# A two-feed-forward, one-attention block in float32: the first stage written out chunk by chunk, with work moved between engines and the first maxima spread over chunks 8 to 16

## The chip, the cores and the metric

One core of a Trainium2 chip runs the whole kernel in one launch. The metric is device microseconds of that core; lower is better.

## The reference, cut to what matters

The input x is 4 x 2048 tokens of 256 features, all float32. Three residual blocks follow each other:

```python
x = x + 0.5 * ffn(layernorm(x))        # first stage, part one
x = x + attn(layernorm(x))             # projections in the first stage, attention in the heads
x = x + 0.5 * ffn(layernorm(x))        # last stage
# ffn:  xr, xk = mixes of x and the token before it, weighted by mu_r, mu_k
#       sigmoid(xr @ W_r.T) * (relu(xk @ W_k.T)**2 @ W_v.T)
# attn: q, k, v = x @ qkv_w.T + qkv_b; q, k rotated: q*cos + rotate_half(q)*sin
#       softmax(q @ k.T / 4) @ v per head (16 heads of 16), then x @ proj_w.T + proj_b
```

## The kernel before, in words

**Engines and order.** Each engine (TensorE or PE, VectorE or DVE, ScalarE or ACT, GpSimd or POOL, and SyncE or SP, which issues the transfers) runs its own list of instructions in the order in which it is written. Semaphores alone tie the lists together, so a wait blocks everything behind it on its engine. There is no planner.

**First stage.** The 8192 tokens go through in 16 chunks of 512. `ffn_steps` (L286) writes out steps 0 and 1, runs three turns of a hardware loop of four steps, and writes out the rest. In step c, PE does: the k product of chunk c (`product_k` L920, matmuls L930), the transposes of the normalised chunk c+1 (`next_transpose` L973, L866), the r product (`product_r` L936, L873), then for chunk c-1 the transposes of its second normalisation and the q, k and v projections (`project_qkv` L947, matmuls L963 and L873), and at last the value product of chunk c (`value` L978, L873).

DVE does in step c: statistics for chunk c+2 (`statistics` L663), the token mix for c+1 (`mix` L682), the normalisation of c+2 (`normalise` L674, L678), the rotation of q and k of chunk c-1 (`rotate` L738: cosine products L751, then the sine products are subtracted and added, L756 and L758), the bias of the values (`v_bias` L762, L768), the gated sum of chunk c (`combine` L706: gate L714, residual L717), and the statistics and the normalisation of chunk c for the attention. ACT evacuates PSUM, applies relu, square and tanh, adds the q and k bias while it copies PSUM to the SBUF tile `qkpre` (L575), and rounds the rotated q, k to their high half (`high_halves` L578, L583). POOL computes the inverse root (`inverse_root` L425: eps is added on L427, the power is L429), the sine products from `qkpre` (L439) and the low halves, rot minus high (L446). SP stores v (L336) and the halves of q and k (L344) to DRAM.

**Maxima.** Attention subtracts each query's maximum score, so a separate pass forms all scores of a head ahead of time: 32 pairs of score blocks per head, each pair two matmuls (L902) and one DVE reduction over 128 x 1024 (L727). For head 0, 26 pairs are put into steps 14 to 16 (`EARLY_STEP` L76, `EARLY_PAIRS` L77, `first_max` L914, `first_maxima` L732). Six pairs of head 0 and 16 of head 1 follow the stage, and only then the first scores (L1038). Head n forms the second half of head n+1's maxima and the first half of head n+2's (`max_units` L55).

**Heads.** 64 heads (4 batches, 16 heads) of 16 steps each: scores L1038, exponentials on ACT L635, the product with the values L1053, maxima. `load_head` (L347) brings q, k and the values of head n+3 from DRAM in one go once head n-1 is done; the values (L356) go as rows of 16 floats. The negated maxima (L815) become a shift by two small POOL operations (L469, L471), one transpose (L1026), one ACT copy (L605) and two stores into the q slot (L363), in step `shift_step` (L80), three steps after the last maximum.

**Last stage.** The second feed-forward, with the same functions, from L1122, L845 and L640.

Of the kernel before, what the change touches and what calls it, by code (L numbers as in the profile page):

```python
# [18 lines left out]

F32 = mybir.dt.float32  # L20
# [30 lines left out]
HALF_UNITS = UNITS // 2  # L51
# [3 lines left out]
def max_units(n, step):  # L55

    todo = [(1, u) for u in range(HALF_UNITS, UNITS)] + [(2, u) for u in range(HALF_UNITS)]
# [18 lines left out]
EARLY_STEP = CHUNKS - 2  # L76
EARLY_PAIRS = 8 + 10 + 8  # L77


def shift_step(n):  # L80

    return max_done(n) + 3
# [29 lines left out]
def macaron(nc, x, wqkv_t, bqk, bv2, wp_t, pb, wr_t, wk_t, wv_t, mu, cos, sin, ident, out):  # L112
# [8 lines left out]
    with ctx:  # L121
# [17 lines left out]
        eps = sb("eps", [P, CT])  # L139
# [6 lines left out]
        xn = sb("xn", [P, CT, DIM])  # L146
        xnT = sb("xnT", [P, 2, KO, 1 + CHUNK])
        xk = sb("xk", [P, 2, KO, CHUNK])
        xr_even = sb("xr_even", [P, KO, CHUNK])
# [15 lines left out]
        q_slot, k_slot = [sb("q_slot0", [P, SEQ])], [sb("k_slot0", [P, SEQ])]  # L165
# [3 lines left out]
        xn2 = sb("xn2", [P, CT, DIM], F32, early)  # L169
        x2T = sb("x2T", [P, KO, CHUNK], F32, early)  # L170
# [5 lines left out]
        high = sb("high", [P, 4, CHUNK], F32, early)  # L176
        vout = sb("vout", [P, CT, DIM], F32, early)
# [3 lines left out]
        for b in range(1, BATCH):  # L181
# [17 lines left out]
        class Ffn:  # L199
            def __init__(self, n):  # L200
# [3 lines left out]
                self.rstd = sem(f"rstd{n}")  # L204
                self.xn = sem(f"xn{n}")
# [23 lines left out]
        bn_a, stats_a, veps_a, rstd_a, xn_a = (sem(n) for n in ("bn_a", "stats_a", "veps_a", "rstd_a", "xn_a"))  # L229
# [10 lines left out]
        qk_st, v_st = sem("qk_st"), sem("v_st")  # L240
        QK_ST, V_ST = 2 * PARTS * 16, 16


        LOADS = 9
        ONES_LD, SHIFT_LD = 2 * 16, 2 * 16
        head_ld = [sem(f"head_ld{b}") for b in range(BATCH)]
        pad_s = sem("pad_s")
# [34 lines left out]
        def at(i, j):  # L282

            return BCHUNKS * i + j, i + j // BCHUNKS, j % BCHUNKS

        def ffn_steps(eng, step, tail):  # L286

            step(0, 0)
            step(0, 1)
            with eng.Fori(0, CHUNKS // BCHUNKS - 1) as i:  # L290
                for j in range(2, 2 + BCHUNKS):
                    step(i, j)
            for j in range(2, 4 + tail):
                step(CHUNKS // BCHUNKS - 1, j)

        def inner(i, j):

            return not isinstance(i, int)

        def has(i, j, d):  # L300
            return inner(i, j) or 0 <= BCHUNKS * i + j + d < CHUNKS

        def carries_maxima(i, j):
            return not inner(i, j) and BCHUNKS * i + j >= EARLY_STEP

# [13 lines left out]
        def _(sp):  # L319
# [13 lines left out]
            def store_v(i, j):  # L333
                c, b, q = at(i, j)
                sp.wait_ge(vout_s, 2 * c + 2)
                sp.dma_start(v_chunks[:, bass.ds(CT * c, CT), :], vout[:, :, :]).then_inc(v_st, 16)  # L336

            def store_qk(i, j):
                c, b, q = at(i, j)
                sp.wait_ge(high_s, c + 1)  # L340
                sp.wait_ge(low_s, c + 1)
                for a in range(2):
                    for part, of in ((0, high[:, 2 * a:2 * a + 2, :]), (1, rot[:, a, :, :])):
                        sp.dma_start(qk_scr[b, a, part, :, :, q * CHUNK:(q + 1) * CHUNK].rearrange("r p n -> p r n"),  # L344
                                     of).then_inc(qk_st, 16)

            def load_head(h, b):  # L347
# [3 lines left out]
                for half in (0, TILE):  # L351
# [4 lines left out]
                sp.dma_start(vsl[:, b, :, 0:HD],  # L356
                             v_scr[b * SEQ:(b + 1) * SEQ, bass.ds(h * HD, HD)].rearrange("(k p) d -> p k d", p=P)
                             ).then_inc(head_ld[b], 16)
# [820 lines left out]
```

## Time and profile before

| what | us |
|---|---|
| median of 3 runs | 3564.64 (3559.85 to 3567.16) |
| the profiled execution | 3538.91 |
| its span, first to last instruction | 3537.1 |
| first stage, until the first score matmul | 574.74 |
| 64 heads, first score to last score | 574.74 to 3349.1 |
| one head in the middle | 43.35 |
| last stage | some 188 |

The profile names a group of instructions by line and engine, with `out<-in` and the shape. A timeline row gives start, duration, engine, line, operation and, in brackets, how long the engine had been idle before it and what released it. A row of stretches gives start:end, length, then the busy microseconds (and instructions) of PE, PEld (weight loads), DVE, ACT and POOL, the granted TensorE clock as a share of 2.4 GHz, the DMA share and GB/s.

### The profile page before, as it was taken

How to read it: one execution, taken by the hardware profiler on the slowest of the kernel's cores; microseconds unless marked ns; L12 is line 12 of the kernel's file. 1: busy time of each engine (PE TensorE's matmuls, PEld its weight loads, DVE VectorE, ACT ScalarE, POOL GpSimd, SP SyncE). 2: the span in 40 equal slices, each digit the busy share in tenths (PEclk: the TensorE clock that was granted, in tenths of full speed). 3: DMA queues.
4: the chain of work that ended last, by engine and by line, in shares of the span. 5: the costliest groups of instructions: out<-in, count | busy, mean ns of one | idle time of the engine just before them, and what ended most of it. 6: DMA issues, size and time to landing. Idle time of an engine off the chain costs nothing.

```text
span 3537.1 us, 50813 instructions
## 1 busy us (share of the span) xinstructions
PE 3387.7 (96%) x19008; PEld 1491.6 (42%) x19008; DVE 3005.0 (85%) x3296; ACT 2415.6 (68%) x4657; POOL 596.9 (17%) x570
## 2 busy tenths in 40 slices
PE   7888677999999999999999999999999999999899
PEld 5555432333333333333333333333333333333377
DVE  7888677888888888888888888888888888888387
ACT  3333214777777777777777777777777777777733
POOL 3454430111111111111111111111111111111110
PEclk9999887999999999999999999999999999999999
DMA  5222212111111111111111111111111111110011
GB/s 181 88 87 88 104 62 90 40 41 42 42 43 42 43 40 43 41 41 42 41 42 40 40 40 41 40 40 40 40 40 40 40 40 41 42 42 18 1 45 51
DMA packets 196001, 177.42 MB, mean 50 GB/s; under 512 B 136512, under 2 KB 166464, under 8 KB 183232
## 3 DMA queue, kind: packets, MB, share of 16 engines
q1 hardware_dynamic: 194672, 173.56, 15.6%
q8 instruction: 142, 2.33, 0.3%
q10 hardware_dynamic: 1104, 0.85, 0.1%
q14 instruction: 83, 0.68, 0.1%
HBM read 121.84 MB, written 50.33 MB: 49 GB/s over the span
## 4 chain that ended last, share of the span: by engine, by line
PE 90%; DVE 6%; issue 1%; DMA 1%; POOL 1%; ACT 1%; SPq 0%; DVEq 0%; POOLq 0%; ACTq 0%
PE ps L1038 32%; PE ps L1053 29%; PE ps L902 15%; PE ps L873 5%; PE ps L963 3%; PE ps L1066 2%; PE ps L930 2%; DVE xres L717 2%; PE ps L866 1%; DMA vsl<-v_scr 1%; DVE mx L727 1%; PE ps L1060 1%; DVE gate L714 1%; DVE rot L758 0%; DVE bn L666 0%
## 5 line engine op out<-in xcount | busy, mean ns | idle before, releaser
L727 DVE TENSOR_REDUCE mx<-ps 128x1 f32<-128x1024 f32 x2048 | 2408.9, 1217 | 361.4 <-PE ps L902 359.0
L635 ACT ACTIVATE probs<-ps 128x512 f32<-128x512 f32 x4096 | 2114.6, 603 | 497.1 <-PE ps L1038 491.6
L1038 PE MATMUL ps<-q_slot,k_slot 50*128 50x512 f32 x4096 | 1506.8, 449 | 9.5 <-ACT probs L635 9.1
L902 PE MATMUL ps<-k_slot,q_slot 48*128 48x512 f32 x4096 | 1242.9, 449 | 56.6 <-DMA vsl<-v_scr 29.6
L1038 PEld LDWEIGHTS ps<-q_slot,k_slot 50*128 50x128 f32 x4096 | 680.3, 185 | 1227.0 <-ACT probs L635 1110.8
L1053 PE MATMUL ps<-probs,vsl 128*32 128x512 f32 x8192 | 1091.9, 605 | 0.7 <-ACT probs L635 0.7
L902 PEld LDWEIGHTS ps<-k_slot,q_slot 48*128 48x128 f32 x4096 | 516.5, 186 | 135.9 <-DVE mx L727 61.1
L477 POOL TENSOR_TENSOR rowsum<-oT,minus_one 128x16 f32<-128x16 f32 x64 | 186.5, 2914 | 1340.9 <-DVE oT L822 1340.9
L1053 PEld LDWEIGHTS ps<-probs,vsl 128*32 128x32 f32 x8192 | 161.2, 108 | 251.0 <-ACT probs L635 170.6
L494 POOL TENSOR_TENSOR xres<-y_sb,xres 128x256 f32<-128x256 f32 x64 | 47.2, 737 | 767.4 <-ACT y_sb L615 767.4
L963 PE MATMUL ps<-x2T,w_qkv 128*128 128x512 f32 x256 | 141.6, 703 | 0.7 <-ACT x2T L568 0.7
L866 PE MATMUL ps<-idf,xn 128*128 128x128 f32 x384 | 63.9, 321 | 69.2 <-DVE xn L678 69.2
L575 ACT ACTIVATE qkpre<-ps,b_qk 128x512 f32<-128x512 f32 x64 | 44.0, 687 | 120.7 <-PE ps L963 120.6
L439 POOL TENSOR_TENSOR prod<-qkpre,sin_t 128x512 f32<-128x512 f32 x64 | 104.8, 1659 | 109.2 <-ACT qkpre L575 109.2
L930 PE MATMUL ps<-xk,w_k 128*128 128x512 f32 x256 | 117.5, 602 | 5.1 <-DVE xr_even L702 5.1
L545 ACT ACTIVATE relu<-ps 128x512 f32<-128x512 f32 x64 | 38.1, 596 | 121.5 <-PE ps L930 121.5
L873 PE MATMUL ps<-w_v,kact 128*128 128x256 f32 x512 | 116.6, 380 | 0.5 <-ACT y_sb L615 0.5
L873 PEld LDWEIGHTS ps<-w_v,kact 128*128 128x128 f32 x512 | 96.9, 190 | 14.8 <-issue 1.0
L583 ACT ACTIVATE high<-rot 128x2048 fp32r<-128x2048 f32 x16 | 30.6, 1911 | 105.7 <-DVE rot L758 105.7
L717 DVE SCALAR_TENSOR_TENSOR xres<-gate,xres 128x512 f32 (+1 forms) x64 | 97.5, 1523 | 5.2 <-DVE gate L714 3.9
L866 PEld LDWEIGHTS ps<-idf,xn 128*128 128x128 f32 x384 | 54.2, 167 | 91.5 <-DVE xn L678 65.9
L751 DVE TENSOR_TENSOR rot<-qkpre,cos_t 128x512 f32<-128x512 f32 x64 | 76.3, 1233 | 17.7 <-ACT qkpre L575 17.2
(57 smaller groups left out, 1515.1 us busy)
## 6 DMA issues: line engine op xcount, KB each, us to landing
q_slot<-qk_scr SPq DMA_DIRECT2D x128, 256.0 KB
k_slot<-qk_scr SPq DMA_DIRECT2D x128, 256.0 KB
qk_scr<-high SPq DMA_DIRECT2D x32, 512.0 KB, 4.2
qk_scr<-rot SPq DMA_DIRECT2D x32, 512.0 KB, 4.9
q_slot<-qk_scr SPq DMA_DIRECT2D x128, 128.0 KB
k_slot<-qk_scr SPq DMA_DIRECT2D x128, 128.0 KB
v_scr<-vout SPq DMA_DIRECT2D x16, 512.0 KB, 2.9
vsl<-v_scr SPq DMA_DIRECT2D x64, 128.0 KB
```

What stands on the lines that cost most here:

```text
L439: last = nc.gpsimd.tensor_tensor(prod[:, a, half, :], qkpre[:, a, 1 - half, :], sin_t[:, span], ALU.mult)
L477: nc.gpsimd.tensor_tensor(rowsum[:, :], oT[:, :, HD], minus_one[:, :], ALU.pow).then_inc(rs_s, 1)
L635: nc.scalar.activation(probs[:, s % 2, j, :], bank(("score", n, s, j)), ACT.Exp, scale=SCALE).then_inc(exps, 1)
L717: nc.vector.scalar_tensor_tensor(out=xs, in0=g, scalar=0.25, in1=xs, op0=ALU.mult, op1=ALU.add).then_inc(f.out, 1)
L727: nc.vector.tensor_reduce(mx[:, b % 2, pair // 2, pair % 2:pair % 2 + 1], m_ps[:, k:k + 2, :].rearrange("p a n -> p (a n)"), AX.X, ALU.max ...
L866: last = nc.tensor.transpose(to[:, ko, t * P:(t + 1) * P], src[:, t, ko * P:(ko + 1) * P], idf[:, :])
L873: last = nc.tensor.matmul(to[:, t // 2, (t % 2) * DIM:(t % 2 + 1) * DIM], lhsT[:, ko, t * P:(t + 1) * P], w[:, ko, cols], start=ko == 0, s ...
L902: return nc.tensor.matmul(m_ps[:, kc % 2 if early else kc, :], q_slot[b][rows, qb * P:(qb + 1) * P].bitcast(F32R), k_slot[b][rows, kc * 51 ...
L930: last = nc.tensor.matmul(k_ps[:, mo, :], w_k[:, ko, mo * P:(mo + 1) * P], xk[:, par, ko, :], start=ko == 0, stop=ko == KO - 1)
L963: last = nc.tensor.matmul(k_ps[:, u % 2, :], w_qkv[:, ko, u * P:(u + 1) * P], x2T[:, ko, :], start=ko == 0, stop=ko == KO - 1)
L1038: nc.tensor.matmul(bank(("score", n, s, j)), k_slot[b][rows, s * P:(s + 1) * P].bitcast(F32R), q_slot[b][rows, j * 512:(j + 1) * 512].bitc ...
L1053: last = nc.tensor.matmul(o_ps[VCOLS * j:VCOLS * (j + 1), :], vsl[:, n % BATCH, s, :], probs[:, s % 2, j, :], start=s == 0, stop=s == KB - 1)
```

## The change

All first and last stage steps are written out; no hardware loop is left. In the first stage:

- the second operand of normalisation (minus mean times inverse root) is formed by one small DVE and one small POOL operation, and both normalisations move from DVE to ACT (from chunk 2 on for the feed-forward's, for all chunks for the attention's); eps moves from POOL to DVE;
- the low halves move from POOL to DVE, one step later (after the next step's first statistics); the high halves are made in two parts, for q and for k, with separate store semaphores;
- the rotation is done for q and k apart, with four instead of two sums on DVE; the cosine products read `qkpre` in SBUF, as before;
- the values are evacuated by ACT without bias; POOL adds the bias to the loaded values of each head (`bias_values`), and the product with the values waits for it;
- on ACT the square comes after both gates and the first half of the q, k evacuation;
- 42 pairs of maxima (32 of head 0, 10 of head 1) go into steps 8 to 16, four per step and ten in the last; the head then does 44 units of head n+1 and 20 of head n+2, and the shift follows two steps after the last maximum instead of three;
- head 0's q, k load is issued in step 7, its values in four parts in steps 8 to 11, batch 1's in step 15, the others after the stage; in the heads the values of head n+2 are loaded on their own, after the shift store of head n+1.

```diff
-HALF_UNITS = UNITS // 2
+AHEAD_UNITS = 20
-EARLY_STEP = CHUNKS - 2
-EARLY_PAIRS = 8 + 10 + 8
+EARLY_STEP = CHUNKS // 2
+EARLY_PAIRS = PAIRS + AHEAD_UNITS // 2
-    return max_done(n) + 3
+    return max_done(n) + 2
...
             def step1(c):            # SP
+                if c >= 2:
+                    store_low(c - 2)
+                if c == EARLY_STEP - 1:
+                    sp.wait_ge(pad_s, 3)
+                    first_load(0)
+                if EARLY_STEP <= c < EARLY_STEP + 4:
+                    load_values(0, c - EARLY_STEP, 4)
+                if c == CHUNKS - 1:
+                    sp.wait_ge(f1.rps, 2 * CHUNKS)
+                    first_load(1)
+                if c == CHUNKS:
+                    store_shift(0, 0)
+                if c >= 1:
+                    store_v(c - 1)
+                    store_high(c - 1)
...
+            def bias_values(n):      # POOL, in head n - 1
+                pool.wait_ge(v_ld[b], 16 * (h + (4 if b == 0 else 1)))
+                nc.gpsimd.tensor_tensor(v, v, b_v[...].to_broadcast([P, KB, HD]), ALU.add).then_inc(v_biased, 1)
...
+            def step1(c):            # ACT
+                    relu_k(f1, c)
+                    evacuate_T(f1, c + 1)
+                if c == CHUNKS:
+                    copy_shift(0, t_ps[:, 0, :])
+                    normalise(c - 1, 1, xn2, nmr_a, tps_a, xn_a)
+                    ffn_r(f1, c, 0)
+                    evacuate_x2T(c - 1)
+                    ffn_r(f1, c, 1)
+                    evacuate_qk(c - 1, 0)
+                    square_k(f1, c)
+                    evacuate_qk(c - 1, 1)
+                    normalise(c + 2, 0, xn, f1.nmr, f1.tps, f1.xn)
+                    high_halves(c - 1, 0)
+                    evacuate_v(c - 1)
+                    high_halves(c - 1, 1)
...
+            def rotate(c):           # DVE
+                    dve.wait_ge(lo_st, HALF_ST * c)
+                for a in range(2):
+                    for half in range(2):
+                        dve.wait_ge(qev, 4 * c + u + 1)
+                        nc.vector.tensor_tensor(rot[:, a, half, :], qkpre[:, a, half, :], cos_t[:, span], ALU.mult)
+                    early_maximum(c + 1, 1)
+                for a in range(2):
+                    dve.wait_ge(prod_s, 2 * c + 1 + a)
+                    nc.vector.tensor_tensor(rot[:, a, 0, :], rot[:, a, 0, :], prod[:, a, 0, :], ALU.subtract)
+                    nc.vector.tensor_tensor(rot[:, a, 1, :], rot[:, a, 1, :], prod[:, a, 1, :], ALU.add)
+                early_maximum(c + 1, 1)
...
+            def step1(c):
+                    statistics(c + 2, 0, f1.bn, f1.stats, f1.veps, f1.nmr)
+                    low_halves(c - 2)
+                    mix(f1, c + 1)
+                    rotate(c - 1)
+                    combine(f1, c)
+                    statistics(c, 1, bn_a, stats_a, veps_a, nmr_a)
+                    early_maximum(c, 1)
...
+            def next_transpose(f, c): # PE
+                if f is f1 and c > EARLY_STEP + 1:
+                    pe.wait_ge(mxd, 4 * (c - 1 - EARLY_STEP))
...
+                    transpose_x2(c - 1)
+                    project_qk(c - 1, 0)
+                    early_max(c, 1)
+                    project_qk(c - 1, 1)
+                    early_max(c, 1)
+                    project_v(c - 1)
+                    value(f1, c, True)
+                early_max(c, 1)
...
+            ffn_steps(step1, 1)
+            early_max(CHUNKS, 3)
```

## Rows read from the trace of the kernel before

**Rows 1.** The page, parts 1 and 2: busy time, and granted clock by slice.
```profile
PE 3387.7 (96%) x19008; PEld 1491.6 (42%) x19008; DVE 3005.0 (85%) x3296; ACT 2415.6 (68%) x4657; POOL 596.9 (17%) x570
...
PEclk9999887999999999999999999999999999999999
```

**Rows 2.** Busy time by stretch: chunk steps 2 to 13, 14, 15, 16 on, heads.
```profile
53.72:409.90 356.18, 302.24 (x1057) 196.95 (x1056) 299.46 (x553) 122.50 (x180) 179.43 (x108) 0.90 0.24 89
409.90:467.52 57.62, 33.70 (x105) 18.54 (x103) 30.73 (x42) 11.90 (x16) 11.91 (x7) 0.73 0.23 76
467.52:501.40 33.88, 29.66 (x102) 16.64 (x100) 28.43 (x36) 8.82 (x14) 11.15 (x7) 0.95 0.21 78
501.40:574.74 73.34, 36.76 (x104) 16.10 (x105) 52.04 (x59) 6.60 (x9) 16.74 (x11) 0.65 0.32 107
617.35:660.70 43.35, 43.35 (x265) 17.06 (x265) 38.38 (x35) 34.08 (x67) 5.38 (x6) 1.00 0.14 41
3287.00:3302.00 15.00, 12.49 (x70) 3.68 (x70) 0.00 (x0) 12.35 (x25) 0.42 (x2) 1.00 0.01 3
```

**Rows 3.** Timeline of step 12, all engines.
```profile
353.06 4.94 POOL L446 TENSOR_TENSOR rot<-rot,high 128x2048 fp32r<-128x2048 f32 x1 [4.57 <-ACT high L583]
...
354.36 4.20 DVE L717 SCALAR_TENSOR_TENSOR xres<-gate,xres 128x512 f32 x1 [0.15 <-DVE gate L714]
...
361.92 1.38 DVE L678 TENSOR_SCALAR xn<-xres,mv,rstd 128x256 f32 x4 [1.50 <-POOL rstd L429]
...
363.35 1.97 PE L866 MATMUL ps<-idf,xn 128*128 128x128 f32 x8 [4.44 <-DVE xn L678]
...
365.15 9.30 PE L963 MATMUL ps<-x2T,w_qkv 128*128 128x512 f32 x16
...
371.64 2.94 POOL L439 TENSOR_TENSOR prod<-qkpre,sin_t 128x512 f32<-128x512 f32 x2 [4.33 <-ACT qkpre L575]
371.66 5.91 DVE L751 TENSOR_TENSOR rot<-qkpre,cos_t 128x512 f32<-128x512 f32 x4 [1.03 <-ACT qkpre L575]
```

**Rows 4.** Timeline of PE in step 1.
```profile
30.11 3.60 PE L930 MATMUL ps<-xk,w_k 128*128 128x512 f32 x8
...
38.19 1.09 PE L866 MATMUL ps<-idf,xn 128*128 128x128 f32 x8 [0.16 <-DVE xn L678]
...
39.62 7.35 PE L963 MATMUL ps<-x2T,w_qkv 128*128 128x512 f32 x16 [0.34 <-ACT x2T L568]
...
53.72 3.60 PE L930 MATMUL ps<-xk,w_k 128*128 128x512 f32 x8
```

**Rows 5.** Groups by line, 60 to 420 us: line, count, busy us, mean ns.
```profile
L575 ACT ACTIVATE qkpre<-ps,b_qk 128x512 f32<-128x512 f32 x48 | 33.0, 687 | 70.7 <-PE ps L963 70.7
...
L678 DVE TENSOR_SCALAR xn<-xres,mv,rstd 128x256 f32 (+1 forms) x96 | 33.1, 407 | 18.0 <-POOL rstd L429 18.0
...
L768 DVE TENSOR_TENSOR vout<-ps,b_v 128x512 f32<-128x512 f32 x24 | 15.4, 681 | 0.0
...
L758 DVE TENSOR_TENSOR rot<-rot,prod 128x1024 f32<-128x1024 f32 x12 | 14.6, 1218 | 0.0
```

**Rows 6.** Groups by line and form, whole run: ACT's 128x256 copy and the maxima.
```profile
L615 ACT ACTIVATE y_sb<-ps 128x256 f32<-128x256 f32 x64 | 24.6, 384 | 74.5 <-PE ps L1066 74.5
...
L727 DVE TENSOR_REDUCE mx<-ps 128x1 f32<-128x1024 f32 x2048 | 2408.9, 1217 | 361.4 <-PE ps L902 359.0
```

**Rows 7.** The page, part 6: KB each, us from issue to landing.
```profile
qk_scr<-rot SPq DMA_DIRECT2D x32, 512.0 KB, 4.9
```

**Rows 8.** Timeline where the loads are waited for.
```profile
447.20 0.80 PE L902 MATMUL ps<-k_slot,q_slot 48*128 48x512 f32 x2 [18.68 <-DMA vsl<-v_scr]
...
558.16 18.19 DVE L727 TENSOR_REDUCE mx<-ps 128x1 f32<-128x1024 f32 x16 [12.79 <-PE ps L902]
```

**Rows 9.** Timeline of SP in one head.
```profile
1037.96 1.34 SPq L363 DMA_DIRECT2D q_slot<-shiftT  x2
1053.32 0.64 SPq L352 DMA_DIRECT2D q_slot<-qk_scr  x1
```

More of the change, by code:

```diff
@@ L18 @@
 from contextlib import ExitStack
+from itertools import cycle
 F32 = mybir.dt.float32
@@ L50 @@
 SCALE = float(HD) ** -0.5
[L51 removed]
+AHEAD_UNITS = 20
 def max_units(n, step):
[L57 removed]
+    todo = [(1, u) for u in range(AHEAD_UNITS, UNITS)] + [(2, u) for u in range(AHEAD_UNITS)]
     if isinstance(n, int):
@@ L279, in macaron, with ffn_steps, has, next_of @@
         W_LD_1, W_LD, W_LD_A = 16 * len(FIRST_LOADS), 16 * len(FFN_LOADS), 16 * len(ATTN_LOADS)
[L282 to L304, printed above, removed]
+        def ffn_steps(step, tail):
+            for c in range(CHUNKS + tail):
+                step(c)
+        def has(c):
+            return 0 <= c < CHUNKS
+        def next_of(numbers, count):
+            return [next(numbers) for _ in range(count)]
+        def carries_maxima(c):
+            return EARLY_STEP <= c <= CHUNKS
         def head_steps(step):
@@ L562, in qk_evacuate, with ffn_r, normalise @@
-            def qk_evacuate(i, j):
-                c, b, q = at(i, j)
+            def ffn_r(f, c, m):
+                act.wait_ge(f.rps, 2 * c + 1 + m)
+                if c:
+                    act.wait_ge(f.out, 2 * c - 1 + m)
+                nc.scalar.activation(gate[:, 2 * m:2 * m + 2, :].rearrange("p a d -> p (a d)"), r_ps[:, m, :],
+                                     ACT.Tanh, scale=0.5).then_inc(f.gate, 1)
+            def normalise(c, w, to, s_nmr, s_free, s_xn):
+                act.wait_ge(s_nmr, c + 1)
+                if c:
+                    act.wait_ge(s_free, 2 * c)
+                for t in range(CT):
+                    last = nc.scalar.activation(to[:, t, :], xres[:, CT * c + t, :], ACT.Identity,
+                                                scale=rstd[:, w, t:t + 1], bias=nmr[:, w, t:t + 1])
+                last.then_inc(s_xn, 1)
@@ new lines, in low_halves, with open_ffn @@
+            def low_halves(c):
+                dve.wait_ge(high_s, 2 * c + 2)
+                whole = rot[:, :, :, :].rearrange("p a f n -> p (a f) n")
+                nc.vector.tensor_tensor(whole.bitcast(F32R), whole, high[:, :, :], ALU.subtract).then_inc(low_s, 1)
+            def open_ffn(f, landed):
+                for c in range(2):
+                    if landed:
+                        dve.wait_ge(landed[c], 16)
+                    statistics(c, 0, f.bn, f.stats, f.veps, f.nmr if landed else None)
+                    if c:
+                        if landed:
+                            dve.wait_ge(w_ld_1, W_LD_1)
+                        mix(f, 0)
+                        dve.wait_ge(f.tps, KO)
+                    normalise(c, 0, xn, f.rstd, f.xn)
@@ L912, in _ @@
-            first_pairs = iter(range(EARLY_PAIRS))
-            def first_max(i, j):
-                if carries_maxima(i, j):
-                    pair = next(first_pairs)
-                    max_pair(landed(0, 0), 0, 2 * pair)
-            def product_k(f, i, j, first_stage):
-                c, b, q = at(i, j)
-                par = q % 2
+                return nc.tensor.matmul(m_ps[:, kc % 2 if PAIRS * n + u // 2 < EARLY_PAIRS else kc, :],
+                                        q_slot[n % BATCH][rows, qb * P:(qb + 1) * P].bitcast(F32R),
+                                        k_slot[n % BATCH][rows, kc * 512:(kc + 1) * 512].bitcast(F32R), start=True, stop=True)
@@ new lines, in max_pair, with early_max, product_k @@
+            def max_pair(n, u):
+                max_pair_free(n, u)
+                max_unit(n, u)
+                max_unit(n, u + 1).then_inc(mps, 1)
+            early_pairs = iter(range(EARLY_PAIRS))
+            def early_max(c, count):
+                for k in next_of(early_pairs, count if carries_maxima(c) else 0):
+                    if k and k < PAIRS:
+                        pe.wait_ge(f1.xnT, 2 * min(c + 2, CHUNKS))
+                    max_pair(k // PAIRS, 2 * (k % PAIRS))
+            def product_k(f, c, first_stage):
+                par = c % 2
```

621 lines of the change are left out of this document (284 added, 337 removed).

## The prediction

> **What bounds the kernel now.** I read the page first: PE is busy 96% of the span and its granted clock falls below 0.9 only in slices 5 to 7 [rows 1]. So the heads look full, and the loose time lies in the first stage. The busy times by stretch confirm it. A head takes 43.35 us with PE busy in all of it at clock 1.00, DVE in 38.4, ACT in 34.1, POOL in 5.4 [rows 2]. The first stage lasts until 574.74 us, and in it no engine is full: twelve steps (2 to 13) take 356.18 us, 29.68 each, with PE busy 302, DVE 299 and a clock of 0.90; step 14 takes 57.6, step 15 33.9, and the rest up to the first score 73.3 [rows 2].
>
> The timeline of step 12 shows why 29.68. PE waits 4.44 us for the second normalisation (DVE), then runs the transposes in 1.97 and the q, k projection in 9.30 [rows 3]; in step 1, after a wait of 0.16, the same two took 1.09 and 7.35 [rows 4]. So a long wait is followed by slow matmuls: the reader should compare these two pairs of durations, the slow pair ran partly at the lower of the clock's two levels, 1.2 instead of 2.4 GHz. The normalisation is late because DVE's residual sum took 4.20 where a 128x512 operation takes 0.68 [rows 3, 5]; it ended just as POOL's 4.94 us subtraction ended (353.06 to 358.00) [rows 3]. PE and DVE thus take turns, and POOL stops DVE inside its turn. The waits for loads come on top: 18.68 us in step 14, where the first maxima wait for head 0's load, whose values go last; 12.79 on DVE before the second head's maxima; then 16 reductions in a row, 18.19 us [rows 8].
>
> **What a step costs after the change.** PE first, since nothing is removed from it. Step 1 of the old trace runs from 30.11 to 53.72 with only 0.16 and 0.34 us of waits ahead of two blocks: 23.6 us for one full set of products [rows 4]. That is the floor.
>
> DVE next. It is busy 299.46/12 = 24.95 per step [rows 2]. Out go both normalisations (33.1/12 = 2.76), the value bias (15.4/12 = 1.28) [rows 5] and the residual's stop of 3.5, since POOL's long subtraction is gone. In come the low halves, 128x2048, twice a 128x1024 sum of 1.22 [rows 5], so 2.44, and two tiny operations per statistics, 0.3. Sum: 20.15. The four sums on 128x512 cost what the two on 128x1024 did. The cosine products read the SBUF copy before as after, so against this kernel that part is no change: their four still take 5.91 beside the sine products [rows 3], and this is inside the 24.95.
>
> A new wait stands ahead of the rotation: the low halves, now made at the start of the step, must have landed. Landing takes 4.9 us [rows 7] plus some 1 for two issues, and the token mix behind which it hides takes 4.0 (an estimate from rows 5: one sum of 1.22 and four 128x512 operations of 0.68), so DVE waits 1.9. Behind this wait stand the cosine products, the residual and the next statistics; PE waits for those. Waiting for the fourth evacuated block and the last sine product adds some 1.5. DVE's ring is then 23.6 us, as long as PE's. I take **24.0** for steps 2 to 7 (0.4 for handing over between them). Bounds: 23.6, and 27.1 if the stop of 3.5 returns on another operation.
>
> Here the Trainium skill speaks against the change. First the row: the four cosine products took 5.91 us while POOL multiplied sines, 1.47 each, against 0.6 each if a 128x512 sum takes half of 1.22 [rows 3, 5]. The sum above carries it. The Trainium skill's page "SBUF — State Buffer", section "Who interferes with whom", says that a DVE operation with two SBUF inputs and a GpSimd operation exclude each other, the second waiting for the whole of the first; the rows agree with it, and by it the low halves and the four separate sums can be stopped too. That case is rival (a) below.
>
> ACT receives eight 128x256 operations. Each costs between the 128x256 copy, 0.38, and the biased 128x512 form, 0.69 [rows 5, 6]; the copy has the size, so I take 0.47, 3.8 per step (3.0 to 5.5). With 122.5/12 = 10.2 of before [rows 2] and 1.2 for the values it stays under 16 of 24, so PE's blocks cover it. On the path, the attention's normalisation now goes from statistics through POOL to ACT; it must be done when PE ends its k, transpose and r blocks, 7.9 us after the step's start (30.11 to 38.19, less the wait of 0.16 [rows 4]). In the old step 358.56 (the residual's end) to 361.92 (the normalisation's start), 3.36, held statistics and 1.50 of POOL [rows 3]. So: second residual 1.5 (two operations of 0.68), statistics 2.0, POOL 1.5 (its eps sum goes, a product of the same size comes), ACT 1.9: 6.9, hidden with 1.0 to spare, and up to 0.9 of it is used at the upper bound of ACT.
>
> **Steps 8 to 15** carry four pairs of maxima each: 4 x 1.22 = 4.87 on DVE [rows 6], which brings its ring to 28.0; PE gets 4 x 0.43 = 1.7 (two 512-column matmuls at full clock, an estimate). There is one pair of banks, shared with the transposes, so each pair waits for the reduction before it and the next transposes for the fourth. I take **28.5**. Bounds: 25.3 (PE's 23.6 + 1.7) and 32 (28.5 + 3.5). Head 0's load is issued in step 7, one step ahead of the first maxima, the values in quarters over four steps, so the 18.68 us are gone; uncovered they would come back once, at most.
>
> **Step 16 and what follows it**: last residual, statistics, reduction 5.3; two more pairs one by one 3.8; shift transpose, two pairs around the older low halves 4; transposes and copy 1.5; q, k products with two pairs between 8.7; the last cosine products, two pairs and four sums 6; high halves, value copies and low halves 5; three pairs one by one at 1.22 + 0.5 each. Together some 39 (the same terms, 0.5 for each evacuation between); I take **38**, as the third pair is only issued, not reduced, when scores start. Bounds 32 and 50 (each hand-over 1 us longer). The head's first product with values waits for the last store and POOL's bias; both end about when the first exponentials do.
>
> **The start**: the square now stands behind both gates, so step 0's value product starts some 2 us later, and step 2 starts at 56.0 instead of 53.7.
>
> Old: first score at 574.7. New: 56.0 + 6 x 24.0 + 8 x 28.5 + 38 = 466.0. Gain **108.7**.
>
> **The heads.** Six pairs more are left to them, three steps of head 62. Steps without maxima there run 25 exponentials in 15.0 us [rows 2], 2.4 each four, beside 43.35/16 = 2.71 of a full step, so 0 to 1; at most 6 x 1.22 = 7.3. POOL's bias per head, an eighth of the 4.94 that POOL took for 128x2048 [rows 3], 0.6, and at most that whole 4.94, lies in POOL's 38 idle us [rows 2]. The shift comes two steps (5.2 us) later: old store issue 1037.96, new 1043.2, over at 1044.5; the next head's loads are issued at 1053.32, when this head ends [rows 9], and its first scores stand one step (2.7) earlier, so 6 us are left for landing. The values' load, some 19 us (taken from the 18.68 of [rows 8]), moves behind it and holds SP's queue until about 10 us into the next head, and the next q, k loads go behind that, still 15 us ahead of the next shift store. Cost 0. The last stage loses a POOL operation per chunk and its loop addresses, gains a tiny DVE one: 0, within 3. Unrolled code: the heads already run so; 0.
>
> The profiled execution (3538.91) becomes 3430.2. The median shown is 25.7 above it, so the forecast for the median is 3564.64 - 108.7 = **3456**.
>
> **Rivals.** (a) *The lock bites more often.* POOL's sines now overlap the sums of q, and its power the low halves; if one stop like the 3.5 of L717 falls into every step, steps take 27.5 and 32: +21 + 28, 3505. For it: DVE's ring is as long as PE's. Against: the order on DVE leaves statistics, which POOL did not delay, beside the power.
>
> (b) *The ring is set by stores and hand-overs, not by the two engines*, so steps stay at 29.7 and only the load waits, the stretched clock in 14 and the reductions after the stage (18.2) go: 18.7 + 12.8 + 18.2 + about 7, 3508. For it: no engine was above 85% in steps 2 to 13. Against: the 4.2 us stop and the slow matmuls are plainly seen.
>
> (c) *Slower: the shift lands late in every head.* Place: SP's queue, where the value load of 19 us now precedes the next q, k load. It decides from 108.7/63 = 1.73 us per head. If the shift waited for one value load's remainder, say 5.2 us in each head, 62 x 5.2 = 322: 3778. Against: some 15 us between the queue's end and the store.
>
> (d) *The clock stays up and the waits vanish*: steps at 23.6 and 26, tail 34: -2 - 20 - 4, 3430.
>
> **How the numbers follow.** Forecast 0.58, (a) 0.19, (b) 0.08, (c) 0.05, (d) 0.10. The range 3422 to 3508 takes in the forecast with its bounds, (d) and most of (a). 0.2%, 7 us, is what a measurement of this kernel can tell: faster 0.94 (all but (c) and 0.01), same 0.01, slower 0.05.
>
> **What would show it.** Right: q, k products back near 7.3 us per step, no POOL subtraction of 4.9, residual sums of 0.7, steps near 24 and 28.5, first score near 466, heads of 43.35. Wrong: DVE operations of 2 us or more beside POOL's sines in each step (a); idle time ahead of L751 ended by a store, over 3 us (b); heads above 45 with PE waiting for the shift's stores (c).

## The result, and the profile after

The median fell from 3565.71 us (3559.85 to 3567.16, 4 runs) to 3437.80 (3422.78 to 3442.84, 4 runs): ratio 0.9637, 95% interval 0.9604 to 0.9671. The forecast was 3456 with a range of 3422 to 3508. The profiled execution after took 3441.45, its span is 3439.3. The first score stands at 456.5 instead of 574.7; the forecast said 466.0.

The page of the kernel after, busy times and granted clock by slice, to be read beside [rows 1]:

```profile
PE 3371.3 (98%) x19008; PEld 1480.9 (43%) x19008; DVE 2936.5 (85%) x3272; ACT 2490.5 (72%) x4825; POOL 583.4 (17%) x601
...
PEclk9999989999999999999999999999999999999799
```

The dip of the clock in slices 5 to 7 has shrunk to one slice, but there is a new one near the end (7 in slice 38). Both have a place below.

Busy time by stretch of the kernel after (columns as in [rows 2]): steps 2 to 7, step 8, steps 9 to 15, step 16 to the first score, a middle head, and 43.35 us of the last head.

```profile
55.89:193.83 137.94, 135.89 (x530) 92.07 (x528) 120.85 (x259) 90.14 (x157) 69.10 (x48) 1.00 0.34 122
193.83:226.97 33.14, 27.07 (x98) 17.00 (x96) 22.57 (x47) 16.25 (x28) 9.63 (x8) 0.90 0.38 133
226.97:415.80 188.83, 176.92 (x661) 109.46 (x660) 160.82 (x298) 99.92 (x172) 75.19 (x52) 0.99 0.28 99
415.80:456.51 40.71, 21.94 (x68) 11.29 (x67) 27.92 (x38) 9.68 (x16) 8.13 (x8) 0.74 0.36 132
1000.00:1043.35 43.35, 43.35 (x267) 17.02 (x271) 38.38 (x35) 34.08 (x68) 6.08 (x7) 1.00 0.14 43
...
3187.55:3230.90 43.35, 40.97 (x130) 11.45 (x126) 5.92 (x27) 21.81 (x43) 7.00 (x6) 0.50 0.00 1
```

Six steps of 22.99 us now have PE busy 135.89 of 137.94 at clock 1.00; before, twelve steps of 29.68 had it busy for 85% at 0.90. Step 8 is 33.1, steps 9 to 15 are 26.98 each. A middle head takes 43.35, as before. In the last head the clock was 0.50.

The timeline of step 6 after, all engines, answers to [rows 3]:

```profile
147.85 3.60 PE L975 MATMUL ps<-xk,w_k 128*128 128x512 f32 x8
...
149.19 0.69 DVE L776 SCALAR_TENSOR_TENSOR xres<-gate,xres 128x512 f32<-128x512 f32 x1
...
152.10 1.01 POOL L446 TENSOR_TENSOR rstd<-veps,minus_half 128x4 f32<-128x4 f32 x1 [6.74 <-DVE veps L734]
...
153.43 2.08 ACT L589 ACTIVATE xn<-xres,nmr,rstd 128x256 f32<-128x256 f32 x4 [0.37 <-POOL nmr L449]
...
153.94 2.28 DVE L826 TENSOR_TENSOR rot<-rot,high 128x2048 fp32r<-128x2048 f32 x1
154.11 2.98 POOL L446 TENSOR_TENSOR rstd<-veps,minus_half 128x4 f32<-128x4 f32 x1 [0.72 <-DVE veps L734]
...
155.56 0.86 PEld L917 LDWEIGHTS ps<-idf,xn 128*128 128x128 f32 x8 [0.18 <-ACT xn L589]
155.61 1.04 PE L917 MATMUL ps<-idf,xn 128*128 128x128 f32 x8
...
156.99 7.10 PE L1000 MATMUL ps<-x2T,w_qkv 128*128 128x512 f32 x16 [0.34 <-ACT x2T L598]
...
160.40 0.69 DVE L813 TENSOR_TENSOR rot<-qkpre,cos_t 128x512 f32<-128x512 f32 x1
...
161.47 6.89 POOL L459 TENSOR_TENSOR prod<-qkpre,sin_t 128x512 f32<-128x512 f32 x4 [3.85 <-ACT qkpre L606]
...
165.46 1.76 DVE L819 TENSOR_TENSOR rot<-rot,prod 128x512 f32<-128x512 f32 x1
```

Read it along the chain. The residual takes 0.69 where it took 4.20. The normalisation, now on ACT, ends at 155.51; PE's transposes start at 155.61, and their weights waited 0.18 for it. So 7.66 of the step's first 7.76 us are used, and the wait of 4.44 is gone, but by a hair. Transposes and q, k products take 1.04 and 7.10 instead of 1.97 and 9.30. Where DVE and POOL meet, one of them still stands: a power that takes 1.01 alone takes 2.98 beside the low halves, and a sum that takes 0.68 alone takes 1.76 beside the sines. None of these is what PE waits for.

Two waits that remain, from the timelines of steps 8 and 16 after (the rows of SP last as long as the issue was held):

```profile
193.98 7.20 SPq L336 DMA_DIRECT2D v_scr<-vout  x1
201.22 2.04 SPq L340 DMA_DIRECT2D qk_scr<-high  x2
203.31 3.04 SPq L340 DMA_DIRECT2D qk_scr<-rot  x2
...
212.82 2.33 DVE L813 TENSOR_TENSOR rot<-qkpre,cos_t 128x512 f32<-128x512 f32 x2 [6.47 <-DMA qk_scr<-rot]
...
423.63 0.80 PE L947 MATMUL ps<-k_slot,q_slot 48*128 48x512 f32 x2 [6.59 <-DMA k_slot<-qk_scr]
```

In step 8 a store of values whose issue took 0.36 in step 6 took 7.20: head 0's load, issued from 180.18 on, stands ahead of it in the queue. Behind it the low halves' store takes 3.04 to issue, and the cosine products wait 6.47 for its landing. In step 16 PE waits 6.59 for the second head's load ahead of that head's first maxima (before, DVE stood idle for 12.79 ahead of them [rows 8]).

**Where the gain of the profiles is.** First score 118.2 earlier; 64 heads 2794.9 instead of 2774.4, so 20.5 given back; last stage 187.9 against 188.0. That makes 97.8, and the two profiled executions differ by 97.46. The medians differ by 127.9, and the experiments with the last head below say why.

The 118.2 itself falls into two parts. Steps 2 to 13 took 356.2 before and take 305.9, a gain of 50.3, though six of them now carry maxima. From step 14 to the first score it was 164.8 and is 94.7, a gain of 70.1; step 2 starts 2.2 later. So more than half of the gain lies where head 0's load was waited for and the maxima stood together. That part is read from the two profiles alone: no run below puts the load and the maxima back.

### The profile page after: what moved, and what is told of

Its sections match the earlier page's. It is cut to its first block, busy times and chain, and to the rows that moved or that the text cites. A ratio compares the mean times of both kernels' runs of the same rounds, so it can differ in the third digit from the quotient of the medians.

```text
span 3439.3 us, 50295 instructions
## 1 busy us (share of the span) xinstructions
PE 3371.3 (98%) x19008; PEld 1480.9 (43%) x19008; DVE 2936.5 (85%) x3272; ACT 2490.5 (72%) x4825; POOL 583.4 (17%) x601
## 4 chain that ended last, share of the span: by engine, by line
PE 96%; DVE 1%; DMA 1%; ACT 1%; issue 1%; SPq 1%; POOL 0%; ACTq 0%; DVEq 0%
PE ps L1093 32%; PE ps L1110 30%; PE ps L947 16%; PE ps L924 7%; PE ps L975 3%; PE ps L1000 3%; PE ps L1123 2%; PE ps L917 1%; PE ps L1117 1%; DMA k_slot<-qk_scr 1%; PE ps L1062 0%; ACT probs L689 0%; DVE mx L784 0%; ACT x2T L598 0%; DMA qk_scr<-rot 0%
## 5 line engine op out<-in xcount | busy, mean ns | idle before, releaser
L481 POOL CAST shift<-negmax 128x16 fp32r<-128x16 f32 x64 | 12.7, 198 | 806.2 <-DVE negmax L791 806.2
L446 POOL TENSOR_TENSOR rstd<-veps,minus_half 128x4 f32<-128x4 f32 x48 | 73.1, 1524 | 299.5 <-DVE veps L734 299.5
L1000 PE MATMUL ps<-x2T,w_qkv 128*128 128x512 f32 x256 | 117.7, 607 | 4.8 <-ACT x2T L598 4.8
L722 DVE BATCH_NORM_STATS2 bn<-xres 128x6 f32<-128x256 f32 x192 | 67.2, 412 | 38.3 <-issue 37.6
L813 DVE TENSOR_TENSOR rot<-qkpre,cos_t 128x512 f32<-128x512 f32 x64 | 49.6, 778 | 56.5 <-ACT qkpre L606 49.7
L669 ACT ACTIVATE y_sb<-ps 128x256 f32<-128x256 f32 x64 | 24.7, 385 | 76.4 <-PE ps L1123 76.4
```

Of the source, the lines that this page charges most:

```text
L446: nc.gpsimd.tensor_tensor(rstd[:, w, :], veps[:, w, :], minus_half[:, :], ALU.pow).then_inc(s_rstd, 1)
L1000: last = nc.tensor.matmul(k_ps[:, u % 2, :], w_qkv[:, ko, u * P:(u + 1) * P], x2T[:, ko, :], start=ko == 0, stop=ko == KO - 1)
```

## The experiments

All eleven have the kernel after as their base, except for two on the kernel before (e8, e9). None leaves out work. This table has, from the profiled execution of each, the mean length of steps 2 to 7, step 8, the mean of steps 9 to 14 (of 9 to 13 for before, e8 and e9, where the load stretches step 14), the first score, the stretch from first to last score, and the time of the profiled execution.

| kernel | 2 to 7 | 8 | 9 to 14 | first score | scores | time |
|---|---|---|---|---|---|---|
| before | 29.8 | 29.9 | 29.5 | 574.7 | 2774.4 | 3538.91 |
| after | 22.99 | 33.1 | 26.97 | 456.5 | 2794.9 | 3441.45 |
| e1 cosines from PSUM | 23.6 | 34.1 | 26.99 | 459.7 | 2775.4 | 3425.19 |
| e2 low halves on POOL | 28.9 | 32.0 | 33.8 | 533.7 | 2796.2 | 3521.66 |
| e3 normalisation on DVE | 24.2 | 35.6 | 26.94 | 468.3 | 2794.2 | 3454.12 |
| e4 split load, late | 22.99 | 40.1 | 26.98 | 463.0 | 2782.1 | 3435.13 |
| e5 filler in the last heads | 22.99 | 32.8 | 26.97 | 455.2 | 2774.7 | 3419.93 |
| e6 split load, ahead | 22.99 | 25.4 | 26.98 | 448.6 | 2775.1 | 3414.25 |
| e7 e6 and fourth pair earlier | 22.99 | 25.9 | 26.30 | 444.4 | 2780.0 | 3417.40 |
| e8 before, low halves on DVE | 26.8 | 28.0 | 27.1 | 555.7 | 2775.6 | 3521.23 |
| e9 before, filler | 29.8 | 30.2 | 29.4 | 575.4 | 2774.3 | 3539.52 |
| e10 e7 and filler | 22.99 | 26.5 | 26.31 | 444.8 | 2773.8 | 3408.75 |
| e11 values copied on DVE | 24.06 | 33.7 | 29.02 | 477.2 | 2796.0 | 3465.80 |

In its first stage e5 is the kernel after, instruction for instruction; their first scores lie 1.3 apart, which shows the scatter between two executions. Of the kernels after, e5, e9 and e10 several executions were timed, of the other experiments one.

**e1, the cosine products from PSUM.** This undoes no part of the change, as the kernel before reads SBUF here too. It tests the copy. (PE's waits for DVE's read, added with it, are not shown.)

```diff
-nc.vector.tensor_tensor(rot[:, a, half, :], qkpre[:, a, half, :], cos_t[:, span], ALU.mult)
+nc.vector.scalar_tensor_tensor(out=rot[:, a, half, :], in0=k_ps[:, half, :], scalar=b_qk[:, u:u + 1],
+                               in1=cos_t[:, span], op0=ALU.add, op1=ALU.mult)
...
```

> Undo the title's part: the cosine products read q and k from PSUM (bias added in the same instruction), and PE may overwrite a bank only after DVE has read it. My theory (PE's list sets steps 2 to 7 at 22.99 us, DVE's ring is hidden, and no cosine product collides with the sines there any more): no gain in steps 2 to 7, a loss of 0.3 to 1 us per step as PE waits for DVE's product before the second half of the projection; steps 9 to 15 27.0 to 28; first score at 458 to 470 (456.5 now). Rival (the cosine products lose time to POOL's reads of SBUF): cosine products shorter beside the sines, steps 9 to 15 about 1 us shorter, first score near 448.

```profile
138.61 3.67 PE L1002 MATMUL ps<-x2T,w_qkv 128*128 128x512 f32 x8 [0.29 <-DVE rot L813]
```

Reading the SBUF copy is worth 0.6 us per step in steps 2 to 7 and 3.2 us at the first score: with the products from PSUM, PE also waits for DVE's read before it may write the block again, as in the line above from step 5. The rival fell, as steps 9 to 14 did not move. In the kernel after the cosine products took 0.69 beside the sines; there it was POOL that stood, 1.75 per sine product against 1.27 in e1. The time as a whole is lower than after's for another reason: first to last score took 2775.4.

**e2, the low halves back on POOL**, right after the sine products.

```diff
-                if has(c - 2):
-                    low_halves(c - 2)        # DVE
+                    low_halves(c - 1)        # POOL, behind sine_products(c - 1)
```

> Undo one part: the low halves go back to POOL, right behind the sine products as before the change. My theory (POOL's 4.9 us subtraction stops DVE's residual sum and delays the inverse root): residual sums of 4 us again, steps 2 to 7 at 25.5 (22.99 now), steps 9 to 15 at 29.5 (26.97 now), first score near 490. Rival (PE's floor and the earlier normalisation alone carry the gain): steps as now, first score near 456.

The mechanism held and the size was far off (28.9 and 33.8 per step for the expected 25.5 and 29.5): the first score goes to 533.7, 77 us later. The timeline of step 4, POOL, DVE's residual and PE:

```profile
113.83 4.52 POOL L465 TENSOR_TENSOR rot<-rot,high 128x2048 fp32r<-128x2048 f32 x1 [3.64 <-ACT high L627]
113.91 5.00 DVE L782 SCALAR_TENSOR_TENSOR xres<-gate,xres 128x512 f32<-128x512 f32 x1
...
124.57 1.97 PE L915 MATMUL ps<-idf,xn 128*128 128x128 f32 x8 [3.96 <-ACT xn L595]
126.47 8.98 PE L998 MATMUL ps<-x2T,w_qkv 128*128 128x512 f32 x16
```

The residual, started 0.08 after POOL's operation, ended 0.56 after it: it stood for the whole of POOL's 4.52. The normalisation is then 3.96 late for PE, and PE's next two blocks take 0.93 and 1.88 longer than in step 6 of the kernel after, at a granted clock of 0.90 in the stretch instead of 1.00. 3.96 + 0.93 + 1.88 = 6.8, against 6.5 that this step grew by and 5.9 in the mean of steps 2 to 7: the stop is paid twice, once as a wait and once as slow matmuls.

By the Trainium skill's page "SBUF — State Buffer", section "Who interferes with whom", the shared port pair is an exclusive lock between DVE and GpSimd; the 5.00 us residual, which ended 0.56 after POOL's operation and takes 0.69 alone, agrees.

**e3, the attention's normalisation back on DVE.**

```diff
-                    normalise(c - 1, 1, xn2, nmr_a, tps_a, xn_a)     # ACT
+                    normalise(c, 1, xn2, rstd_a, xn_a)               # DVE, behind statistics and a maximum
```

> Undo one part: the attention's normalisation goes back to DVE (the other one stays on ACT). My theory (DVE has 2.9 us a step to spare in steps 2 to 7 and none in steps 9 to 15; the normalisation costs it 1.4 us and a wait of 1.2 to 1.5 for POOL): steps 2 to 7 at 23 to 24, steps 9 to 15 at 29 to 30, first score at 472 to 484. Rival (PE bounds every step): no change, 456.

Step 2 stayed at 22.99 and the five after it took 23.1 to 26.2; the first score is 11.7 later, a little less than expected. But steps 9 to 14 didn't move (26.94). They have four operations of 0.41 more on DVE, and these cost nothing: this part of the theory, that DVE's total sets these steps, fell.

**e4 and e6, head 0's load in two halves.** e4 put each half behind the stores of values and high halves; e6 puts it directly behind the store of the low halves (the diff is e6's; the argument that picks the half is left out):

```diff
-                if c == EARLY_STEP - 1:
+                if c == EARLY_STEP - 2:
                     sp.wait_ge(pad_s, 3)
-                    first_load(0)
+                    first_load(0, (0,))
+                if c == EARLY_STEP - 1:
+                    first_load(0, (TILE,))
```

> Head 0's q, k load goes in two halves behind the stores of steps 6 and 7, instead of whole ahead of the stores of step 7. My theory (in step 8 SP's list is held by that load, so the stores are late and DVE waits 6.5 us for the landing): step 8 falls from 33.1 to 27.0, first score at 450. Rival (the value loads or the sheer traffic delay the stores): step 8 stays above 31.

> The kernel after with head 0's load of queries and keys in two halves, each directly behind the store of the low halves of steps 6 and 7, where the whole load stood in step 7. My theory: step 8 is 33.1 us long because the whole load, some 20 us of the queue, holds back the stores of the high halves and values of step 7, so that the cosine products of step 8 wait 6.5 us for a store; a half takes some 10 us and is over before the next low halves. Step 8 then takes 27 to 28 us, steps 6 and 7 stay at 23.0, first score 450 to 452. Rival: any load in these steps delays the stores that DVE needs; then steps 6 or 7 grow by 3 to 6 us and the first score stays at 454 or later.

DVE's waits from 150 to 260 us, first e4, then e6 (total, times, longest):

```profile
DVE rot L815 <- DMA qk_scr<-rot: 20.6, 2, 10.5
```

```profile
DVE rot L815 <- DMA qk_scr<-rot: 0.2, 1, 0.2
```

The same halves, one step position apart: just ahead of a low store they hold it, and step 8 grows to 40.1; just behind one they have a whole step to land, and step 8 falls to 25.4. So e4 missed its forecast of 27.0, and e6 went below its 27 to 28. The long step 8 was not the load as such, which e6 issues in the same two steps: it was its place in front of the stores.

**e7, the fourth pair of maxima earlier**: behind the r product on PE, behind the token mix on DVE, on top of e6.

```diff
                 if has(c):
                     product_r(f1, c, True)
+                    early_max(c, 1)
...
                     value(f1, c, True)
-                early_max(c, 1)
+                else:
+                    early_max(c, 1)
```

> The split load as in the run beside it, and in steps 8 to 15 the fourth pair of maxima moved from the end of the step to behind the r product on TensorE, and on VectorE from behind the statistics to behind the token mix. My theory: steps 8 to 15 are set by TensorE, which waits 1.28 us ahead of the transposes for the reduction of the fourth pair; that wait goes and the steps take 25.5 to 26.0 instead of 26.97, first score 438 to 443. Rival (the ring of VectorE sets these steps, as the prediction had it): the order of the reductions changes nothing, steps stay at 26.9 to 27.0 and the first score stays where the split load alone puts it.

The wait in question, in step 10 of the kernel after (the profile names no releaser; in the program it is the reduction of the fourth pair):

```profile
258.93 1.06 PE L917 MATMUL ps<-idf,xn 128*128 128x128 f32 x8 [1.28 <-issue]
```

Steps 9 to 13 fell from 26.97 to 26.12 and the first score by 4.2 against e6. The direction held, and the rival, that DVE's ring sets these steps, fell; the size is two thirds of the 1.28 that I took for the wait, since PE now waits 0.6 for a reduction in five of these steps (3.0 in all). The first score, 444.4, is later than the 438 to 443 that I expected.

**e11, the value copies on DVE**, behind the rotation, ahead of the gated sum.

```diff
-                    evacuate_v(c - 1)        # ACT
+                    copy_values(c - 1)       # DVE, two 128x512 copies out of PSUM
```

> The kernel after with the two value copies of each step (128x512, out of PSUM) on VectorE behind the rotation, instead of on ACT; the bias stays in the heads. It adds some 1.3 us per step to VectorE's 20.1. My theory: TensorE alone sets steps 2 to 7 (22.99), with VectorE's 2.8 us of slack behind it, so these steps stay at 23.0 to 23.3; steps 8 to 15 (26.97, VectorE 25.0) stay at 27.0 to 27.4. Rival (the prediction's picture: VectorE's ring is as long as TensorE's): steps grow by the whole 1.3, to 24.3 and 28.3, and the first score from 456.5 to 475.

Both theories missed: steps 2 to 7 grew by 1.07 (not 0, not 1.3), steps 9 to 14 by 2.05. The timeline of step 4 shows the place:

```profile
103.28 1.27 DVE L819 COPY vout<-ps 128x512 f32<-128x512 f32 x2
...
104.08 3.60 PE L974 MATMUL ps<-xk,w_k 128*128 128x512 f32 x8
...
110.73 2.07 ACT L589 ACTIVATE xn<-xres,nmr,rstd 128x256 f32<-128x256 f32 x4 [1.43 <-POOL nmr L449]
...
112.86 1.09 PE L916 MATMUL ps<-idf,xn 128*128 128x128 f32 x8 [0.85 <-ACT xn L589]
```

The copies stand ahead of the gated sum and the statistics. The normalisation ends at 112.80, 8.72 after the step's start instead of 7.66, and these 1.06 are what the step grew by. So DVE's total is not the bound (20.1 of 22.99) and neither is PE alone: the chain of residual, statistics, POOL and normalisation is as long as PE's three blocks ahead of the transposes. In steps 9 to 14 the copies cost more than their length, while e3's operations, which come behind the statistics, cost nothing there. The timeline of PE in step 11 shows why:

```profile
298.27 1.27 PE L916 MATMUL ps<-idf,xn 128*128 128x128 f32 x8 [2.48 <-issue]
299.33 5.14 PE L923 MATMUL ps<-w_r,xr_odd 128*128 128x256 f32 x16
```

The copies delay the reduction of the fourth pair, and PE waits 2.48 for it instead of 1.28: 1.20 more in each of these steps. In steps 9, 11 and 13 the r product behind the wait then also runs partly at the lower clock, 5.14 instead of 3.62. Steps of 29.86 and 28.2 alternate.

**e8, the kernel before with its low halves on DVE**, at the end of DVE's step.

```diff
-                    low_halves(i, j - 1)     # POOL, behind sine_products
+                if has(i, j, -1):
+                    low_halves(i, j - 1)     # DVE, behind the attention's normalisation
```

> The kernel before with one change alone: the subtraction that makes the low halves (128x2048) moves from POOL to the end of VectorE's step. My theory: POOL's 4.9 us subtraction stops VectorE's residual sum, and this is what stretches the old steps; without it no residual sum takes over 1.5 us beside it and steps 2 to 13 fall from 29.68 to 25 to 26.5 us, first score from 574.7 to 520 to 535, whole time some 40 to 55 us below the kernel before. Rival: the long steps came from the stores and from turn-taking of TensorE and VectorE, and 2.4 us more on VectorE cost what the stop saves: steps stay at 28.5 to 30, first score 560 to 575.

The stop is gone, as the group of the residual sums over steps 2 to 13 shows; the head's load is waited for longer:

```profile
L710 DVE SCALAR_TENSOR_TENSOR xres<-gate,xres 128x512 f32 x22 | 15.2, 692 | 2.3 <-DVE gate L707 1.9
```

```profile
421.03 0.80 PE L903 MATMUL ps<-k_slot,q_slot 48*128 48x512 f32 x2 [27.61 <-DMA vsl<-v_scr]
```

Steps 2 to 13 average 27.0 instead of 29.68, so 32 us until step 14, below the 38 to 56 that the expected steps make; step 14 and what follows give 13 back, and the wait that was 18.68 [rows 8] is 27.61. First score 555.7, 19 earlier, less than half of what I expected. So the subtraction alone doesn't explain 22.99. The parts do not add: undone one at a time in the kernel after, it costs 5.9 per step; removed alone from the kernel before, it gives 2.7, where both normalisations still stand on DVE. The trace shows where most of the rest stands: in steps 2 to 13 PE still waits 28.8 us for the normalisation on DVE, 2.4 per step (53.9 us before, 4.5 per step), at a granted clock of 0.94. How the other moved operations share this was not taken apart further. And the time given back from step 14 on shows that head 0's load is a bound of its own there.

**e5, e9 and e10, the last head.** From the end of the maxima on, a pair of 512-column products that nobody reads takes their place on PE, in the kernel after (e5), in the kernel before (e9), and with e7 (e10):

```diff
                     if units:
                         max_pair(of, u)
+                    elif n == HEADCOUNT - 1 or s > max_done(n) + 1:
+                        filler(n)
```

> The kernel after, with one pair of 512-column products into the two idle banks of the maxima in every place of the last two heads where no maxima are left (nobody reads them, so nothing of the output changes). My theory: the last head loses about 20 us in the profile after only because TensorE, with shorter work per step there, is granted the lower clock; with the filler the clock stays at 1.00 until the last score, the stretch from first to last score is 2774 to 2779 us instead of 2794.9, and the whole time 3416 to 3422 us with little spread between runs. Rival: the clock falls for another reason, then the stretch stays at 2786 to 2800 and the whole at 3430 or more; or the filler itself costs TensorE time, up to 16 steps of 0.4 us each = 7 us, so 3427.

> The kernel before with the same filler as in the kernel after: a pair of 512-column products that nobody reads in every place of the last two heads where no maxima are left; nothing else changes. My theory: the profile of before (3538.91) happened to keep the clock at 1.00 in the last head, and its other executions (3540.97 to 3567.16, granted clock 0.968 to 0.977) lose some 20 us there; with the filler all executions take 3534 to 3546 us, and the spread falls below 8 us. Rival: the spread of before comes from the first stage, whose clock is below 1 in long stretches; then the filler leaves the median at 3555 to 3565 and the spread at 20 us or more.

> The kernel after with the split load behind the low halves of steps 6 and 7, the fourth pair of maxima moved, and the filler in the last two heads. My theory: the three gains add, as each lies in another stretch: first score 444 to 445, first to last score 2774.6, whole time 3406 to 3412 us, spread below 6 us. Rival: without the idle time the stage's last steps run at the lower clock and the gain of the first stage is given back there; then 3413 to 3420.

43.35 us of scores behind the last maxima, in the profiles of before, of e5 and of e10:

```profile
3285.10:3328.45 43.35, 36.84 (x200) 11.34 (x199) 4.36 (x14) 34.13 (x68) 6.16 (x8) 1.00 0.01 2
```

```profile
3186.25:3229.60 43.35, 43.35 (x266) 17.25 (x263) 11.32 (x37) 34.09 (x68) 6.99 (x6) 1.00 0.00 1
```

```profile
3175.15:3218.50 43.35, 43.35 (x266) 17.26 (x263) 11.32 (x37) 34.07 (x68) 6.99 (x6) 1.00 0.00 1
```

Compare them with the last row of the stretches after, above: there, at 0.50, ACT got through 43 operations in this time instead of 68. The filler costs nothing (2774.7, 2774.3 and 2773.8 from first to last score) and steadies the time: after 3419.93 to 3422.80 (4 runs, against 3422.78 to 3442.84), before 3538.10 to 3544.20 (12 runs, against 3538.40 to 3568.08 in 17 runs beside them). Before gains 0.42% by it (ratio 0.9958, 0.9942 to 0.9974). With the filler in both, the change is worth 3539.18 - 3422.29 = 116.9 us, close to the 120.3 between the first scores of e9 and e5. So some 11 of the 127.9 between the medians are no gain of the change: with the filler they are gone, and against the 17 executions of before (median 3555.07) the difference is 117.3.

**e10 is the fastest**: 3408.75 (3407.47 to 3414.86, 5 runs), ratio to before 0.9600 (0.9575 to 0.9625), 29 us below the median of the kernel after. Its three parts add in the first stage and the heads as expected; the spread, 7.4, is a little over the 6 that I gave.

## Why the prediction was right or wrong, point by point

- **What bounds the first stage: right, as far as it was tested.** The wait for the normalisation, the stopped residual and the slow matmuls behind it were loose time: e2 brings all three back with one move, and the first score with them by 77 us. The stop is not the whole of it: taken out of the kernel before alone (e8), it gives 2.7 of the 6.7 per step.
- **Where the gain lies.** The forecast had 41 us in steps 2 to 13 and 70 from step 14 on; measured were 50.3 and 70.1. The second figure is close, but its terms are not: step 16 and what follows came out longer, steps 14 and 15 shorter.
- **The start: right.** Step 2 at 56.0; measured 55.89.
- **Steps 2 to 7 at 24.0: too long by 1.0, 6.1 us in all.** Two terms failed. PE's floor of 23.6 was read from a step with a wait of 0.16 and slower matmuls behind it (1.09 and 7.35 for 1.04 and 7.10); the wait of 0.34 stands in the new steps too. And the wait of 1.9 for the low halves' landing is 0 here: landing took 3.7, not the 4.9 of [rows 7], and the first cosine product (160.40) starts right behind the token mix. DVE's busy time, 20.15 in the forecast and 20.14 measured, is right by luck: the cosine products were kept at their old time but fell from 5.0 to 2.8 per step, and the sums, taken at 2.4, were stopped and took 4.9.
- **"Hidden with 1.0 to spare": right in sign, the spare mis-sized.** 7.66 of 7.76 us are used, so 0.1. ACT took 2.08 for 1.9, the second residual ended 2.03 after the step's start instead of 1.5, and the statistics took 2.1 for 2.0. In e11 a delay of 1.06 on this chain was paid in full.
- **Steps 8 to 15 at 28.5: right in sum to 6 us, wrong inside.** Measured 33.1 + 7 x 26.98, 222 against 228. The ring of 28.0 (its own terms sum to 28.4) contained the wait of 1.9 that doesn't exist. It also isn't what sets these steps: e3 puts 1.6 more on DVE at no cost, and e7 shortens them by moving the reduction for which PE waits. And the load in step 7 was taken as one that only has to land ahead of the maxima; that it stands in the queue in front of the stores for which DVE waits was left out. It cost 33.1 - 25.4 = 7.7 (e6).
- **Step 16 and tail at 38: 40.7.** The wait of 6.59 for the second head's load was in no term; less this wait the tail is 34.1, 3.9 below the forecast and inside its bounds.
- **Heads at cost 0: the mechanism was right, the clock was missed.** A middle head takes 43.35 and no shift is late. But the steps without maxima that I read at clock 1.00 [rows 2] run at 0.50 in after's profile: 20.5 us. The prediction priced the fewer instructions there and took the clock that one profile showed as given.
- **The offset of 25.7 between median and profile** was carried over as if it were constant. It belongs to the last head too: with the filler before's executions fall to where its profile was (3539.18 against 3538.91). After's own profile took 3.65 more than its median. So the forecast for the profile, 3430.2, was 11 too low, and that for the median 18 too high. In the profile two errors cancel in part: the first score came 9.5 earlier than forecast, and the heads took 20.5 longer. In the median the stage's error and that of the offset add, since by e5 the offset of after is 15.5 (3437.80 - 3422.29). That an offset of about this size stood in the forecast is luck: no term of it holds the last head's clock.
- **The rivals.** (a) The lock does bite on the sums and the power (1.76, 2.98) but not on the chain, and steps came out at 22.99 and 26.98 rather than 27.5 and 32. (b) Stores and hand-overs setting the ring: fell. (c) The shift late in each head: fell, 43.35. (d) The clock up and the waits gone is what steps 2 to 7 did (22.99, under its 23.6), while steps 9 to 15 and the tail stayed above its 26 and 34.

## What to carry to other kernels

Ask of every operation that is moved whether it stands ahead of or behind the work for which the bounding engine waits: in steps 9 to 14, 1.3 us of DVE's time in front cost 2.05 per step and 1.6 behind cost nothing, and DVE's busy share told neither. A transfer that nobody waits for still has a place in a queue; put a big load directly behind the store that someone will wait for, not in front of it. And before a profile is compared with a median, compare the granted clock stretch by stretch: that of the last head differed from execution to execution, by up to 22 us of time.

## What the runs showed of the hardware that I had not expected

In the last head the granted clock sat at 0.50, the lower level of 1.2 GHz, for some 51 us (3186.7 to 3237.9 in after) while PE counted as busy 40.97 of 43.35 with 130 matmuls; in before's profile the same kind of work ran at 1.00 with PE busy 36.84 with 200. So in this trace a busy PE is no sign of the higher clock: the same matmul counts for longer at the lower one. Ahead of the fall PE waited no longer than 0.46 us at a time for the exponentials, and in e1 and e6, which have the same last head and equally short waits, the clock stayed at 1.00. Of the ten profiled executions without the filler four kept 1.00 there (before, e1, e6, e8), and six were at 0.50 for 17 to 65 us. My reading, which no run tested by itself: slow matmuls make the exponentials late, those make the next products late, and so the gaps stay. Twenty-one executions with the filler (e5, e9, e10) show no loss of this size.

By the Trainium skill's page "TensorE: Matmul & The Clock Gate", section "HAM oscillation — how this bites in real kernels", waits for transfers inside a kernel bring TensorE back to the lower clock again and again. The steps of the kernel before agree in kind, though they wait for another engine: behind a wait of 4.44 us the next two blocks took 1.97 and 9.30 instead of 1.09 and 7.35 [rows 3, 4]. The last head shows a fall without such a wait, and with products in its short gaps (e5, e9, e10) the clock stayed at 1.00. What decides, with equal gaps, whether an execution falls stays open.
